# Mamba y sums of the second and third token tiles by accumulating DMAs

**Profiler page.** The page is one execution under the profiler, slowest core; times in us unless marked ns, Lnnn a source line. Parts: engine busy times, 40 slices in busy tenths (PEclk is TensorE's granted clock), DMA queues, the critical chain, the costliest instruction groups (busy, mean ns, idle before and its releaser), DMA issues. The chain is left out here.

```text
span 1152.5 us, 13888 instructions; the slowest of 8 cores (1140.7 to 1152.5 us)
## 1 busy us (share of the span) xinstructions
PE 919.1 (80%) x4468; PEld 615.5 (53%) x4468; DVE 731.1 (63%) x1125; ACT 652.8 (57%) x1452; POOL 598.1 (52%) x400
## 2 busy tenths in 40 slices
PE   7889989988689476878888787887877874777867
PEld 4444445544444154566665665666656663555445
DVE  3411077851632018799877998779997799936641
ACT  1242344422311258978778887788887865624622
POOL 0200044420200009989978998889988898812410
PEclk9999999999899776989789898998989988888979
DMA  9402000000000301020110201102011011030000
GB/s 299 150 1 109 1 1 2 1 1 1 1 0 1 102 22 52 25 96 24 38 56 24 97 24 38 56 25 97 24 38 55 25 46 41 1 119 1 1 1 9
DMA packets 22103, 49.00 MB, mean 43 GB/s; under 512 B 2064, under 2 KB 18960, under 8 KB 20496
## 3 DMA queue, kind: packets, MB, share of 16 engines
q1 hardware_dynamic: 22032, 48.13, 12.7%
HBM read 47.71 MB, written 0.41 MB: 42 GB/s over the span
## 5 line engine op out<-in xcount | busy, mean ns | idle before, releaser
L2325 POOL TENSOR_TENSOR m_db<-m_u,m_bb 128x1024 f32<-128x1024 f32 (+1 forms) x128 | 335.8, 2631 | 6.7 <-DVE m_hh L2237 6.4
L1856 PE MATMUL psum<-cst,m_hh 128*128 128x128 f32 (+1 forms) x1152 | 183.0, 302 | 106.3 <-DVE m_hh L2237 68.3
L1943 ACT ACTIVATE psum<-m_dt,m_am 128x256 f32<-128x256 f32 (+1 forms) x512 | 244.4, 495 | 39.6 <-DVE m_hh L2237 36.7
L1856 PEld LDWEIGHTS psum<-cst,m_hh 128*128 128x128 f32 (+1 forms) x1152 | 140.9, 150 | 150.7 <-DVE m_hh L2237 85.3
L2237 DVE TENSOR_TENSOR_SCAN m_hh<-psum,m_kept,m_db 128x320 f32<-128x320 f32 x256 | 212.1, 866 | 13.4 <-ACT psum L1943 13.1
L2344 POOL TENSOR_TENSOR m_y_pool<-m_y_pool,m_ys 128x512 f32<-128x512 f32 x116 | 147.4, 1272 | 64.7 <-ACT m_ys L1971 64.2
L2237 DVE TENSOR_TENSOR_SCAN m_hh<-psum,m_db 128x512 f32<-128x512 f32 x128 | 151.9, 1210 | 26.1 <-ACT psum L1943 18.6
L837 POOL TENSOR_SCALAR a_pr<-a_pr,a_ri 128x512 f32<-128x512 f32 x64 | 43.7, 696 | 157.3 <-DVE a_ri L646 157.3
L2255 DVE SCALAR_TENSOR_TENSOR m_yt<-psum,m_bc,m_yt 128x512 f32<-128x512 f32 x144 | 105.4, 732 | 14.2 <-PE psum L1856 12.8
L1971 ACT ACTIVATE m_ys<-psum,m_bc 128x512 f32<-128x512 f32 x116 | 78.4, 675 | 26.6 <-PE psum L1854 21.8
L1712 PE MATMUL psum<-m_xn,k_shared 128*128 128x256 f32 (+1 forms) x256 | 84.1, 479 | 3.4 <-DVE m_xn L2195 3.1
(11 more groups left out here) (302 smaller groups left out, 1599.9 us busy)
## 6 DMA issues: line engine op xcount, KB each, us to landing
m_bb<-b_rows SPq DMA_DIRECT2D x16, 640.0 KB, 3.9
m_bb<-b_rows SPq DMA_DIRECT2D x16, 512.0 KB, 3.7
k_shared<-w_in SPq DMA_DIRECT2D x4, 1376.0 KB, 6.4
a_w1a<-w1a_in SPq DMA_DIRECT2D x1, 4096.0 KB, 31.8
a_region<-w1b_in SPq DMA_DIRECT2D x1, 3072.0 KB, 12.0
a_slots<-w1b_in SPq DMA_DIRECT2D x1, 2048.0 KB, 14.6
a_region<-w_in SPq DMA_DIRECT2D x1, 2048.0 KB, 20.2
m_wb<-w_in SPq DMA_DIRECT2D x4, 512.0 KB, 3.6
```

Of the source, the lines that this page charges most:

```text
L1856: mm = nc.tensor.transpose(rows, state[:, tile(g, t)], ident)
L1943: nc.scalar.activation(decays(g, n, e), dt[:, g % 2, e, 0:w], ACT.Exp, scale=am[:, layer_of(g) % 2, e * DS + n:e * DS + n + 1])\
L2325: nc.gpsimd.tensor_tensor(part(db, (DS * g + n) % DB, w, 0, NE).rearrange("p (e w) -> p e w", e=NE), us[:, g % 2, :, 0:w], bb[:, at % 2, n ...
```

**Timings so far.**

- median of the timed runs: 1175.6 us
- profiled execution: 1154.59 us
- its span, slowest core (cores 1140.7 to 1152.5): 1152.5 us
- busy share of PE, VectorE, ScalarE, GpSimd: 80%, 63%, 57%, 52%
- GpSimd, state inputs (line 2325): 335.8 us in 128
- GpSimd, additions of y (line 2344): 147.4 us in 116
- VectorE, scans (line 2237): 212.1 us in 256, 151.9 us in 128
- VectorE, additions of y (line 2255): 105.4 us in 144
- ScalarE, decays (line 1943): 244.4 us in 512
- ScalarE, scaled tiles (line 1971): 78.4 us in 116 into the ring

**Computes.**

```python
def mamba_block(x, ...):                 # x: 64 + 512 tokens, 256 features; 4 layers
    xi, z = jnp.split(xz, 2, axis=-1)    # 512 features each
    ...
    dA = jnp.exp(dt[..., None] * A)      # 16 states per feature
    dBu = dt[..., None] * Bm[:, :, None, :] * xi[..., None]
    def step(h, t):
        da, dbu, c = t
        h = da * h + dbu
        return (h, jnp.einsum('bes,bs->be', h, c))
    ...
    y = ys.transpose(1, 0, 2) + xi * Dp
    y = y * jax.nn.silu(z)
    return jnp.einsum('bse,de->bsd', y, op_w)
```

**Modification.** Tile 0 stays with VectorE. Every scaled state of tiles 1 and 2 is now written by ScalarE into a block of two states. The first pair (states 0 and 1) goes straight into the totals (y_acc), the last pair (14 and 15) stays in its block, and the six pairs between are added to the totals by one DMA each, issued by GpSimd with an accumulating operation: 128 partitions of 2 x 512 elements in even items, 3 x 512 in odd ones. Each such DMA waits for the one before it. There are two blocks. The two (three) sums of an item's totals and those of the last block are added by PE in y_back. The core of the diff:

```diff
             kept = sb("kept", [P, DS, NE])
-            YS = 3
-            y_pool, ys = sb("y_pool", [P, 3, DI]), sb("ys", [P, YS, DI])
-            yt = sb("yt", [P, 2, 2, DI])
+            YS = 2
+            y_acc, ys = sb("y_acc", [P, 5, DI]), sb("ys", [P, YS, 3, DI])
+            yt = sb("yt", [P, 2, DI])
             fold = sb("fold", [P, P // 2])
...
             LAST = DS - 1
-            POOL_STATES = ((1, 2, 3, 4, 5, 6, 7, 8, 9, 10, 11, 12, 13, 14),
-                           (1, 2, 4, 5, 7, 8, 10, 11, 13, 14))
             SCAN_AT = 1
             TURN_AT, ADD_AT = (0, 1, 3), (2, 3, 4)
-            POOL_ADD_AT = 1
+            SUM_AT = 6
+            PAIRS = DS // 2
...
+                return tiles_of(g)[1:]
+            def block_at(g, p):
+                return (PAIRS - 1) * g + p - 1
...
+            def summed(g, p):
+                at = block_at(g, p)
+                n = sum(1 for i in range(ITEMS) for m in range(1, PAIRS - 1)
+                        if block_at(i, m) <= at and block_at(i, m) % YS == at % YS)
+                return y_summed[at % YS], 16 * n
+            def place(n, t):
+                return n % 2 if t == 1 else 2
+            def totals(g):
+                return y_acc[:, 0:2, :] if g % NI == 0 else y_acc[:, 2:5, :]
+            def block_of(g, p):
+                return ys[:, block_at(g, p) % YS, 0:2 + g % NI, :]
             def last_turn(g, n):
                 t = last_tile(g)
                 return f"{g} ht {n if turned(g, n, t) else n + 1} {t}"
-            def last_by_pool(g, t):
...
-                                if any(by_pool(g, n, t) for n in range(DS)):
-                                    pe.wait_ge(pool_done, pr.pool.at(f"{g} y {last_by_pool(g, t)} {t}"))
+                            pe.wait_ge(dve_done, pr.dve.at(f"{g} y {LAST} 0"))
+                            pe.wait_ge(act_done, pr.act.at(f"{g} ys {LAST} {last_tile(g)}"))
+                            pe.wait_ge(*summed(g, PAIRS - 2))
                             if g == 1:
                                 pe.wait_ge(pool_done, pr.pool.at("fold"))
-                        for t in range(2):
-                            mm = nc.tensor.matmul(s[:, tile(g, t)], yt[:, g % 2, t, e * P:(e + 1) * P], ident,
-                                                  start=False, stop=False)
-                        for t in tiles_of(g):
-                            if any(by_pool(g, n, t) for n in range(DS)):
-                                mm = nc.tensor.matmul(s[:, tile(g, t)], y_pool[:, pool_tile(g, t), e * P:(e + 1) * P],
+                        nc.tensor.matmul(s[:, tile(g, 0)], yt[:, g % 2, e * P:(e + 1) * P], ident, start=False, stop=False)
+                        totals_of = totals(g)
+                        for source in (totals_of, block_of(g, PAIRS - 1)):
+                            for k in range(2 + g % NI):
+                                t = 1 + k // 2
+                                mm = nc.tensor.matmul(s[:, tile(g, t)], source[:, k, e * P:(e + 1) * P],
                                                       fold[:, :] if paired(g, t) else ident, start=False,
-                                                      stop=t == last_tile(g))
+                                                      stop=source is not totals_of and k == 1 + g % NI)
                         mm.then_inc(pe_done, pr.pe.step(f"{g} yf {e}"))
...
-                    def first(g, t):
-                        if t == 0 and g >= 2:
+                    def first(g):
+                        if g >= 2:
                             act.wait_ge(pe_done, pr.pe.at(f"{g - 2} yf {NE - 1}"))
-                        act.wait_ge(pe_done, pr.pe.at(f"{g} ht 0 {t}"))
-                        r = rows_of(g, t)
-                        nc.scalar.activation(yt[0:r, g % 2, t, :], full(f"{g} ht 0 {t}")[0:r, :], ACT.Identity,
-                                             scale=bc[0:r, g % 2, t, DR + DS:DR + DS + 1], bias=0.0)\
-                            .then_inc(act_done, pr.act.step(f"{g} y 0 {t}"))
+                        act.wait_ge(pe_done, pr.pe.at(f"{g} ht 0 0"))
+                        nc.scalar.activation(yt[:, g % 2, :], full(f"{g} ht 0 0"), ACT.Identity,
+                                             scale=bc[:, g % 2, 0, DR + DS:DR + DS + 1], bias=0.0)\
+                            .then_inc(act_done, pr.act.step(f"{g} y 0 0"))
                     def scaled(g, n, t):
+                        p = n // 2
                         act.wait_ge(pe_done, pr.pe.at(f"{g} ht {n} {t}"))
-                        if opens(g, n, t):
-                            if g >= NI:
-                                act.wait_ge(pe_done, pr.pe.at(f"{g - NI} yf {NE - 1}"))
-                            dst = y_pool[:, pool_tile(g, t), :]
-                        else:
-                            k = ring_of[g, n, t]
-                            if k >= YS:
-                                i, m, v = pool_units[k - YS]
-                                act.wait_ge(pool_done, pr.pool.at(f"{i} y {m} {v}"))
-                            dst = ys[:, k % YS, :]
+                        if n == 0 and g >= NI:
+                            act.wait_ge(pe_done, pr.pe.at(f"{g - NI} yf {NE - 1}"))
+                        if n % 2 == 0 and p and block_at(g, p) >= YS:
+                            i, m = divmod(block_at(g, p) - YS, PAIRS - 1)
+                            if m + 1 == PAIRS - 1:
+                                act.wait_ge(pe_done, pr.pe.at(f"{i} yf {NE - 1}"))
+                            else:
+                                act.wait_ge(*summed(i, m + 1))
                         at = DR + DS + n - (1 if paired(g, t) else 0)
-                        nc.scalar.activation(dst, full(f"{g} ht {n} {t}"), ACT.Identity,
-                                             scale=bc[:, g % 2, t, at:at + 1], bias=0.0)\
+                        nc.scalar.activation((block_of(g, p) if p else totals(g))[:, place(n, t), :], full(f"{g} ht {n} {t}"),
+                                             ACT.Identity, scale=bc[:, g % 2, t, at:at + 1], bias=0.0)\
                             .then_inc(act_done, pr.act.step(f"{g} ys {n} {t}"))
...
-                    def add(g, n, t):
-                        if n == 0 or by_pool(g, n, t) or paired(g, t):
+                    def add(g, n):
+                        if n == 0:
                             return
-                        r = rows_of(g, t)
-                        y, c = yt[0:r, g % 2, t, :], bc[0:r, g % 2, t, DR + DS + n:DR + DS + n + 1]
-                        dve.wait_ge(pe_done, pr.pe.at(f"{g} ht {n} {t}"))
-                        summed = max(m for m in range(n) if not by_pool(g, m, t))
-                        if summed == 0:
-                            dve.wait_ge(act_done, pr.act.at(f"{g} y 0 {t}"))
+                        y, c = yt[:, g % 2, :], bc[:, g % 2, 0, DR + DS + n:DR + DS + n + 1]
+                        dve.wait_ge(pe_done, pr.pe.at(f"{g} ht {n} 0"))
+                        if n == 1:
+                            dve.wait_ge(act_done, pr.act.at(f"{g} y 0 0"))
                         else:
-                            dve.wait_ge(dve_done, pr.dve.at(f"{g} y {summed} {t}"))
-                        nc.vector.scalar_tensor_tensor(y, full(f"{g} ht {n} {t}")[0:r, :], c, y, ALU.mult, ALU.add)\
-                            .then_inc(dve_done, pr.dve.step(f"{g} y {n} {t}"))
+                            dve.wait_ge(dve_done, pr.dve.at(f"{g} y {n - 1} 0"))
+                        nc.vector.scalar_tensor_tensor(y, full(f"{g} ht {n} 0"), c, y, ALU.mult, ALU.add)\
...
-                    def add(g, n, t):
-                        if opens(g, n, t):
-                            return
-                        k = max(m for m in range(n) if by_pool(g, m, t))
-                        y = y_pool[:, pool_tile(g, t), :]
-                        pool.wait_ge(act_done, pr.act.at(f"{g} ys {n} {t}"))
-                        if not opens(g, k, t):
-                            pool.wait_ge(pool_done, pr.pool.at(f"{g} y {k} {t}"))
-                        nc.gpsimd.tensor_tensor(y, y, ys[:, ring_of[g, n, t] % YS, :], ALU.add)\
-                            .then_inc(pool_done, pr.pool.step(f"{g} y {n} {t}"))
+                    def add(g, p):
+                        pool.wait_ge(act_done, pr.act.at(f"{g} ys {2 * p + 1} {last_tile(g)}"))
+                        if p > 1:
+                            pool.wait_ge(*summed(g, p - 1))
+                        sem_of, _ = summed(g, p)
+                        nc.gpsimd.dma_start(totals(g), block_of(g, p), accum_op=ALU.add).then_inc(sem_of, 16)
                     def sums(i, e):
-                        for t, at in ((1, ADD_AT[1]), (2, ADD_AT[2] + POOL_ADD_AT)):
-                            if due(i, e, at):
-                                g, n = steps[i - 1 - at // NE]
-                                if t in tiles_of(g) and by_pool(g, n, t):
```

(88 more changed lines are left out.)

**Outcome.** Run time went up by 2.1%.

| | before | after |
|---|---|---|
| median of 20 runs each | 1168.22 us | 1189.34 us |
| ratio after to before, 95% interval | | 1.0212 [1.0158, 1.0267] |
| profiled execution | 1154.59 us | 1174.66 us |
| its span, slowest core | 1152.5 us | 1172.8 us |

The change makes the kernel 2.1% slower, some 25 us. Disturbed runs are left out of the ratio, so it is not the quotient of the two medians.

What follows compares the result with a forecast made beforehand. No engine alone was the limit; a loop of ScalarE's decays and VectorE's scans set the pace. Half of VectorE's 17.5 us, less a few us for PE, gave about 6 us gain: 1170 us, range 1143 to 1212.

Steps and rivals of the forecast that it cites:

- slower by over 2%: Whole kernel: the outcome given a chance of 0.24, against 0.63 for within 2% and 0.13 for faster by over 2%.
- GpSimd's 147 us of additions lie off the path: Mamba stage: 116 additions of 1.27 us leave GpSimd, which waits for ScalarE's scaled tiles; no costly group waits for GpSimd.
- VectorE gives back half of its 17.5 us: Mamba stage: VectorE loses 24 additions of 0.73 us, one per even item, five per odd; half of 17.5 us is gain.
- ScalarE's 16 us of scalings: Mamba stage: ScalarE gains 24 scalings of 0.675 us, 16 us; even items stay ScalarE-bound.
- PE gains 80 multiplications, 13 us: Turning y back: 80 small multiplications at the odd window's mean, 13 us, of which a few us were taken off.
- An accumulating DMA of 8 to 9 us is just hidden by two steps: GpSimd's 48 DMAs: 3.9 us of a 640 KB broadcast, doubled, 8 to 9 us, against two steps of 4.4 us.
- The way to the other side: DMAs of 11 to 12 us stall GpSimd 2 to 3 us, 8 x 6 times: up to 125 us less slack, about 1215.

**Why the prediction was wrong.**

The prediction was 1170 us, 0.5% faster, with slower by over 2% the less likely side. The kernel became 2.1% slower. The main cause is the longer way back of the sums on PE (y_back, which stands at the head of each item, one token chunk of a layer): with nothing but the 80 additional multiplications put into the kernel before, it took 1.019 times as long [1.0123, 1.0258], 22 us. The second cause is the accumulating DMAs: without them and the waits for them the changed kernel took 1.0065 times the time of before in place of 1.0212, some 17 us less. A gain of some 12 us stands against both.

- **GpSimd's 147 us of additions lie off the path.** Right in the main. GpSimd lost 100 us of busy time and its waits for the scans rose from 6.4 to 132.9 us over the Mamba stage; the stage became longer. What the prediction passed over: y_back waited for GpSimd's last additions four times, 5.7 us in all.
- **VectorE gives back half of its 17.5 us, as odd items go from VectorE-bound to balanced.** The size came out near, with the DMAs left out and y_back as short as before: 0.9896 times the time of before [0.9806, 0.9985], about 12 us less. The place did not: items 1, 3 and 5, which lose five VectorE additions each, took 76.1, 75.4 and 75.1 us as the mean of four cores (75.4, 75.6 and 75.6 before), while items 2, 4 and 6, which lose one each, became 1.5 to 2.1 us shorter. So the number is in part luck, and what gave the gain stays open. ScalarE's 16 us of scalings, at nothing in the sum, were 11.6 us more of busy time; no run has them alone.
- **PE gains 80 multiplications, 13 us, of which a few us count.** This is the step that failed, twice. The size: the mean of the odd window, 30.74/188 = 0.164 us, is that of a record, and each of these multiplications is two records (4628 against 4468 instructions for 80 multiplications); a call takes 0.22 us in the timeline for 128 columns and 0.17 for 64, and 64 of the one and 16 of the other are some 17 us. The path: only a few of these us were taken off, in a stage where PE is busy 31 to 34 of 40 us. But the additions lie in the first steps of each item, where PE is busy 8.65 of 10 us (9.38 after the change) and the turns of the next states wait behind y_back. There PE's time was paid in full: 22 us measured, or 19.6 by the lengths of the items, for 17 of work. This holds for the sum and not for each item: eight calls (1.8 us) made items 1, 3 and 5 2.1 to 2.6 us longer, twelve (2.4 us) made items 2 and 4 1.7 and 1.4 us longer. With y_back cut by 112 multiplications in the changed kernel the ratio fell from 1.0212 to 0.9916.
- **An accumulating DMA of 8 to 9 us is just hidden by two steps.** This step failed too, both ways. Alone such a DMA lands in 4.6 us (512 KB). But the fifth of an even item starts together with a 640 KB broadcast, set off by the same GpSimd operation, and ahead of the next layer's weights; in item 2 it lands after 9.7 us, and GpSimd and ScalarE stand still for 3.6 and 4.7 us. The DMAs cost some 17 us, where the prediction had nothing. With the weights loaded later the ratio was 1.0119.
- **The way to the other side** that the prediction named, DMAs of 11 to 12 us that stall GpSimd at each of 48 issues, did not come. GpSimd waited for a sum at 6 issues, 16.4 us in all. Its price of 1215 us was not worked out either: 125 us on 1175.6 are 1301, and no row stands behind the slack that takes off the rest.

Together, by the ratios: 22 us for y_back and 17 for the DMAs, less 12 for the gain, are 27 against 25 measured. By the lengths of the items in the profiled executions they are 20 and 12 less 10, 22 against 22. The intervals of the ratios are 6 to 10 us wide to each side for most of these terms, so that differences of a few us between the sums say nothing, and that y_back costs more than the DMAs is likely rather than shown.

**What to carry to other kernels.**

Moving work off an engine that waits for others buys little, and what the move adds elsewhere is to be priced where it lands: not at an engine's mean share of a stage, but in the steps in which it will stand and by what stands behind it in that engine's order. Count what the trace counts: divide an operation's rows by the calls in the code before a mean per row is used as a price. A DMA is priced with what else starts at the same moment, and what is released by the same event starts at the same moment every time.

**What the runs showed of the hardware.**

- An accumulating DMA from SBUF to SBUF takes GpSimd 0.87 us to issue. Alone it landed in 4.6 us for 512 KB and 5.7 us for 768 KB; 512 KB with a broadcast beside it in 7.0 to 8.9 us, with weights too in 9.2 to 10.0 us. The Trainium skill, page DMA: Bandwidth & Descriptors, section Anatomy of one DMA, gives 2.0 us plus the bytes over 436 GB/s for a DMA that GpSimd issues, an estimated 3.2 us for 512 KB; the shortest of these 48, which also add to what stands at their destination, took 4.5 us, and the measurement decides.
- The other DMAs lose as well, as medians: the broadcast of 640 KB went from 3.9 to 5.3 us, the weights from 6.4 to 7.9 (4.3 and 7.1 with the accumulating DMAs left out).
